# Three loads of row constants, the mask and the biases put behind a gather, a norm started earlier, a flag taken later, and filler matmuls ahead of the input product

## What was changed

The transfers of ln1_g, ln1_b, b2, the mask flags, the attention bias and the convolution's constants leave ScalarE's list and go to SyncE's, after its wait for the second gather: ln1_g and ln1_b ahead of the keys, b2, the flags and the bias after the rows b1, ln2_g and ln2_b, the convolution's constants at the end. GpSimd takes the norm's root between the second and the third gather, and its addition of b_in after the normed rows. VectorE makes the normed rows z0 ahead of what waits for g_init; its reductions for the flag move to the hidden layer's rows, as do TensorE's transposes for it. TensorE gets filler matmuls in four places. Waits that are not in the diff are as they were, among them that of VectorE at L811, `dve.wait_ge(ld["ld_rowf"], 48)`, ahead of the gain ln1_g; each of three transfers (ln1_g, ln1_b, b2) adds 16 to that semaphore.

```diff
@@ SyncE
             load_weight(sp, 0)
             sp.wait_ge(ld["gather1"], 16)
+            for i, n in enumerate(("ln1_g", "ln1_b")):
+                sp.dma_start(row_d[:, 2 + i, :], T[n].partition_broadcast(P)).then_inc(ld["ld_rowf"], 16)
             sp.dma_start(Krow[0:KW, :, :], T["k"][TAIL_AT:KEYS, :].rearrange("(t p) d -> p t d", p=KW)).then_inc(ld["ld_k"], 16)
             load_weight(sp, 1)
             sp.dma_start(c2[:, DECAYS:], T["c2"][:, DECAYS:]).then_inc(ld["ld_c2"], 16)
             sp.dma_start(row_h[:, 0, :], T["b1"].partition_broadcast(P)).then_inc(ld["ld_b1"], 16)
             for i, n in enumerate(("ln2_g", "ln2_b")):
                 sp.dma_start(row_h[:, 1 + i, :], T[n].partition_broadcast(P)).then_inc(ld["ld_rowh"], 16)
+            sp.dma_start(row_d[:, 4, :], T["b2"].partition_broadcast(P)).then_inc(ld["ld_rowf"], 16)
+            sp.dma_start(mcol_i[:, 0:TILES_AHEAD], T["mcol"][:, 0:TILES_AHEAD]).then_inc(ld["ld_mflag"], 16)
...
+            sp.dma_start(battn[:, :], T["b_attn"].partition_broadcast(P)).then_inc(ld["ld_battn"], 16)
             sp.dma_start(mtail_i[:, :], T["mrow"][TAIL_AT:KEYS].partition_broadcast(P)).then_inc(ld["ld_mrow"], 16)
...
             load_weight(sp, 3)
+            sp.dma_start(convw[:, :, :], T["conv_w"]).then_inc(ld["ld_conv"], 16)
+            sp.dma_start(convb[:, :], T["conv_b"]).then_inc(ld["ld_conv"], 16)
@@ GpSimd
+            def gather(k):
+                n = WIN[k]
+                g.indirect_dma_start(C[0:n, k, :], None, T["ctx"], bass.IndirectOffsetOnAxis(ap=idx[0:n, k:k + 1], axis=0)).then_inc(ld[f"gather{k}"], 16)
             pool.wait_ge(sem["idx"], 1)
-            for k, n in enumerate(WIN):
-                g.indirect_dma_start(C[0:n, k, :], None, T["ctx"], bass.IndirectOffsetOnAxis(ap=idx[0:n, k:k + 1], axis=0)).then_inc(ld[f"gather{k}"], 16)
+            gather(0)
+            gather(1)
             rsqrt(1, rq0[:, :], r0[:, :])
-            pool.wait_ge(ld["ld_x"], 16)
+            gather(2)
             pool.wait_ge(ld["ld_rowx"], 32)
+            pool.wait_ge(sem["z0"], NT)
             g.tensor_tensor(XB[:, :, :], X[:, :, :], b_in.unsqueeze(1).broadcast_to([P, NT, D]), ALU.add).then_inc(sem["XB"], 1)
...
@@ ScalarE
-            act.dma_start(mcol_i[:, 0:TILES_AHEAD], T["mcol"][:, 0:TILES_AHEAD]).then_inc(ld["ld_mflag"], 16)
...
             act.dma_start(row_d[:, 0, :], T["b_in"].partition_broadcast(P)).then_inc(ld["ld_rowx"], 16)
             act.dma_start(row_d[:, 1, :], T["g_init"].partition_broadcast(P)).then_inc(ld["ld_rowx"], 16)
-            for i, n in enumerate(("ln1_g", "ln1_b", "b2")):
-                act.dma_start(row_d[:, 2 + i, :], T[n].partition_broadcast(P)).then_inc(ld["ld_rowf"], 16)
-            act.dma_start(battn[:, :], T["b_attn"].partition_broadcast(P)).then_inc(ld["ld_battn"], 16)
-            act.dma_start(convw[:, :, :], T["conv_w"]).then_inc(ld["ld_conv"], 16)
-            act.dma_start(convb[:, :], T["conv_b"]).then_inc(ld["ld_conv"], 16)
@@ VectorE
-            dve.wait_ge(ld["ld_rowx"], 32)
-            step(V_.tensor_scalar(gin[:, :], g_init, float(np.exp(np.float32(LOGP))), None, ALU.mult))
-            dve.wait_ge(ld["ld_mflag"], 64)
-            V_.tensor_reduce(mcol[:, 0:1], mcol_i[:, 0:AHEAD], AX.X, ALU.max).then_inc(sem["mcol"], 1)
-            V_.tensor_reduce(mcol[:, 1:2], mcol_i[:, AHEAD:], AX.X, ALU.max).then_inc(sem["mcol"], 1)
             dve.wait_ge(sem["rstd"], 1)
             for t in range(NT):
                 V_.tensor_scalar(z0[:, t, :], X[:, t, :], mv0[:, t, 0:1], rq0[:, t:t + 1], ALU.subtract, ALU.mult).then_inc(sem["z0"], 1)
+            dve.wait_ge(ld["ld_rowx"], 32)
+            step(V_.tensor_scalar(gin[:, :], g_init, float(np.exp(np.float32(LOGP))), None, ALU.mult))
...
@@ TensorE
+            keep_busy(14, 4)
             pe.wait_ge(ld["ld_decays"], 16)
...
+            keep_busy(6, 6)
+            pe.wait_ge(sem["rstd"], 1)
+            keep_busy(4, 6)
             pe.wait_ge(sem["set0"], IDENT)
...
             last.then_inc(sem["z0T_ps"], 1)
+            keep_busy(9, 6)
             pe.wait_ge(sem["zT0"], 2)
...
-            pe.wait_ge(sem["mcol"], 2)
-            for i in range(2):
-                last = TR(bank(0)[0:1, (1 + i) * P:(2 + i) * P], mcol[:, i:i + 1], ident)
-            last.then_inc(sem["mcol_ps"], 1)
...
                 if t == 0:
-                    pe.wait_ge(sem["flag"], 1)
                     weight_sum(0)
```

More of the change, by code:

```diff
@@ L341, in _ @@
                 sp.dma_start(row_h[:, 1 + i, :], T[n].partition_broadcast(P)).then_inc(ld["ld_rowh"], 16)
+            sp.dma_start(row_d[:, 4, :], T["b2"].partition_broadcast(P)).then_inc(ld["ld_rowf"], 16)
+            sp.dma_start(mcol_i[:, 0:TILES_AHEAD], T["mcol"][:, 0:TILES_AHEAD]).then_inc(ld["ld_mflag"], 16)
+            sp.dma_start(mcol_i[:, TILES_AHEAD:AHEAD], T["mrow"][TILES_AHEAD * P:TAIL_AT].partition_broadcast(P)).then_inc(ld["ld_mflag"], 16)
+            sp.dma_start(mcol_i[:, AHEAD:AHEAD + 3], T["mrow"][TAIL_AT:THREES].rearrange("(p a) -> p a", a=3)).then_inc(ld["ld_mflag"], 16)
+            sp.dma_start(mcol_i[:, AHEAD + 3:FLAGS], T["mrow"][THREES:KEYS].partition_broadcast(P)).then_inc(ld["ld_mflag"], 16)
+            sp.dma_start(battn[:, :], T["b_attn"].partition_broadcast(P)).then_inc(ld["ld_battn"], 16)
             sp.dma_start(mtail_i[:, :], T["mrow"][TAIL_AT:KEYS].partition_broadcast(P)).then_inc(ld["ld_mrow"], 16)
@@ L388, in _ @@
                 rsqrt(2 + k, rp[0:n, k:k + 1], rin[0:n, k:k + 1])
-            pool.wait_ge(ld["ld_battn"], 16)
-            g.tensor_scalar(nbattn[:, :], battn[:, 0:1], -1.0, 0.0, ALU.mult, ALU.add).then_inc(sem["g_step"], 1)
             rsqrt(5, rc1[:, :], r1[:, :])
@@ L403, in _ @@
             rsqrt(RSTD2[0], rc2[:, 0:1], r2[:, 0:1])
+            pool.wait_ge(ld["ld_battn"], 16)
+            g.tensor_scalar(nbattn[:, :], battn[:, 0:1], -1.0, 0.0, ALU.mult, ALU.add).then_inc(sem["g_step"], 1)
             pool.wait_ge(ld["ld_mrow"], 16)
@@ L468, in _ @@
             act.dma_start(gres[:, :], T["g_res"]).then_inc(ld["ld_gres"], 16)
-            act.dma_start(mcol_i[:, 0:TILES_AHEAD], T["mcol"][:, 0:TILES_AHEAD]).then_inc(ld["ld_mflag"], 16)
-            act.dma_start(mcol_i[:, TILES_AHEAD:AHEAD], T["mrow"][TILES_AHEAD * P:TAIL_AT].partition_broadcast(P)).then_inc(ld["ld_mflag"], 16)
-            act.dma_start(mcol_i[:, AHEAD:AHEAD + 3], T["mrow"][TAIL_AT:THREES].rearrange("(p a) -> p a", a=3)).then_inc(ld["ld_mflag"], 16)
-            act.dma_start(mcol_i[:, AHEAD + 3:FLAGS], T["mrow"][THREES:KEYS].partition_broadcast(P)).then_inc(ld["ld_mflag"], 16)
             act.dma_start(row_d[:, 0, :], T["b_in"].partition_broadcast(P)).then_inc(ld["ld_rowx"], 16)
             act.dma_start(row_d[:, 1, :], T["g_init"].partition_broadcast(P)).then_inc(ld["ld_rowx"], 16)
-            for i, n in enumerate(("ln1_g", "ln1_b", "b2")):
-                act.dma_start(row_d[:, 2 + i, :], T[n].partition_broadcast(P)).then_inc(ld["ld_rowf"], 16)
-            act.dma_start(battn[:, :], T["b_attn"].partition_broadcast(P)).then_inc(ld["ld_battn"], 16)
-            act.dma_start(convw[:, :, :], T["conv_w"]).then_inc(ld["ld_conv"], 16)
-            act.dma_start(convb[:, :], T["conv_b"]).then_inc(ld["ld_conv"], 16)
             def weight_abs(i):
@@ L786, in _ @@
                 V_.scalar_tensor_tensor(U[0:n, k, :], C[0:n, k, 0:D], rinv[0:n, k:k + 1], gin[0:n, :], ALU.mult, ALU.mult).then_inc(sem["U"], 1)
[L788 to L791, removed]
             dve.wait_ge(sem["XB"], 1)
@@ L839, in _, with live_counts, live_tail @@
             weight_scale(1)
+            def live_counts():
+                dve.wait_ge(ld["ld_mflag"], 64)
+                V_.tensor_reduce(mcol[:, 0:1], mcol_i[:, 0:AHEAD], AX.X, ALU.max).then_inc(sem["mcol"], 1)
+                V_.tensor_reduce(mcol[:, 1:2], mcol_i[:, AHEAD:], AX.X, ALU.max).then_inc(sem["mcol"], 1)
+            def live_tail():
+                dve.wait_ge(sem["mcol_ps"], 1)
+                step(V_.tensor_reduce(mflag[0:1, :], bank(5)[0:1, P:3 * P].rearrange("p (a n) -> p a n", a=2), AX.X, ALU.max))
+                settled()
+                V_.tensor_tensor(flag[0:1, 0:1], mflag[0:1, 1:2], mflag[0:1, 0:1], ALU.is_gt).then_inc(sem["flag"], 1)
             def hidden(t):
@@ L1023, in _ @@
             weight_clip_half(1, 0)
+            live_counts()
             negative_mean(1)
@@ L1028, in _ @@
             weight_clip_half(1, 1)
+            live_tail()
             quantized2(0)
@@ L1369, in _ @@
             keep_busy(16, 5)
+            pe.wait_ge(sem["mcol"], 2)
+            for i in range(2):
+                last = TR(bank(5)[0:1, (1 + i) * P:(2 + i) * P], mcol[:, i:i + 1], ident)
+            last.then_inc(sem["mcol_ps"], 1)
             pe.wait_ge(sem["sc2"], 1)
-            keep_busy(12, 5)
+            keep_busy(12, 6)
             pe.wait_ge(sem["t2"], 1)
-            keep_busy(9, 5)
+            keep_busy(9, 6)
             turned2(0)
```

(1 more changed line is left out.)

## The program it belongs to

```
# block 1: norm, input product, plus decayed sums of context rows
h   = rmsnorm(layernorm(x), g_res) @ W_in.T + b_in
hp  = rmsnorm(ctx, g_init)[..., :256]          # rows are picked by the positions that patch lengths give
x   = x + h + depool(hp, patch_lens)           # decays exp(-dt) along the context rows
# block 2: feed-forward with 8-bit activations and ternary weights
a   = layernorm(layernorm(x), ln1_g, ln1_b)
a   = gelu(quant(a) @ ternary(w1).T + b1)
a   = layernorm(a, ln2_g, ln2_b)
x   = x + quant(a) @ ternary(w2).T + b2
# block 3: attention over the context rows with a mask of keys;  block 4: feed-forward with a convolution
x   = x + softmax(q @ k.T + b_attn + mask) @ v
x   = x + ffn_conv(x)
```

## Baseline

| what | before |
|---|---|
| time, median of 3 (lowest to highest) | 142.85 us (142.03 to 144.55) |
| the profiled execution's own time | 141.93 us |
| its span, slowest core | 140.2 us (cores: 136.9 to 140.2) |
| TensorE matmul busy | 100.3 us (72%) |
| VectorE busy | 97.0 us (69%) |
| ScalarE busy | 74.8 us (53%) |
| GpSimd busy | 41.6 us (30%) |
| DMA moved | 9.91 MB; the 16 engines are busy to about 49 us |
| chain that ended last, by engine | PE 40%, DVE 32%, ACT 9%, DMA 6%, ACTq 6% |

### Profiler output for the unedited kernel

One profiled execution on the slowest core, in us unless ns is written; L12 is line 12 of the kernel. 1 busy time (PEld: TensorE's weight loads), 2 busy tenths in 40 slices (PEclk: granted clock), 3 DMA queues, 4 the chain that ended last, 5 costly groups with the idle time before them and its releaser, 6 DMA issues.

```text
span 140.2 us, 2397 instructions; the slowest of 8 cores (136.9 to 140.2 us)
## 1 busy us (share of the span) xinstructions
PE 100.3 (72%) x844; PEld 68.5 (49%) x845; DVE 97.0 (69%) x273; ACT 74.8 (53%) x140; POOL 41.6 (30%) x64
## 2 busy tenths in 40 slices
PE   0134939981389397497799998999998778484580
PEld 0024227531226296384566766667574665273360
DVE  1857253699968988969559669376773784999940
ACT  0002628559888279982846649634545105464550
POOL 6006735002085931139615002015100011662000
PEclk9999999999559959959999999999999999779999
DMA  3568753999999500000000000000000000000002
GB/s 80 97 162 277 133 141 88 257 215 343 242 254 237 175 7 0 0 2 5 0 0 0 0 7 0 0 0 5 0 0 0 0 5 0 0 2 0 0 14 80
DMA packets 7909, 9.91 MB, mean 71 GB/s; under 512 B 1828, under 2 KB 6852, under 8 KB 7892
## 3 DMA queue, kind: packets, MB, share of 16 engines
q1 hardware_dynamic: 5556, 8.14, 21.7%
q10 hardware_dynamic: 2144, 0.98, 3.7%
q0 software_dynamic: 192, 0.59, 1.3%
HBM read 9.44 MB, written 0.26 MB: 69 GB/s over the span
## 4 chain that ended last, share of the span: by engine, by line
PE 40%; DVE 32%; ACT 9%; DMA 6%; ACTq 6%; issue 4%; POOL 1%; DVEq 0%
PE banks L1468 8%; DMA row_d<-in_g_init 6%; PE banks L1449 5%; ACTq L473 4%; PE banks L1232 4%; PE banks L1171 3%; PE banks L1247 3%; DVE q L890 2%; DVE arena L1122 2%; PE banks L1305 2%; PE banks L1433 2%; DVE arena L1097 2%; DVE arena L868 2%; PE banks L1431 2%; ACT arena L552 2%
## 5 line engine op out<-in xcount | busy, mean ns | idle before, releaser
L1171 PE MATMUL banks<-ones 128*128 128x128 bf16 x255 | 20.3, 236 | 7.2 <-DVE arena L868 2.0
L1171 PEld LDWEIGHTS banks<-ones 128*128 128x128 bf16 x255 | 17.1, 107 | 9.5 <-DVE arena L868 2.2
L1468 PE MATMUL banks<-arena,V 100*32 100x128 f32 x128 | 16.9, 275 | 0.1
L615 ACT ACTIVATE arena<-banks 100x512 f32<-100x512 f32 (+1 forms) x17 | 9.7, 571 | 12.7 <-PE banks L1449 12.6
L1468 PEld LDWEIGHTS banks<-arena,V 100*32 100x32 f32 x128 | 12.7, 109 | 3.1 <-issue 2.8
L378 POOL TENSOR_TENSOR rc<-r,halfpow 128x1 f32<-128x1 f32 (+3 forms) x6 | 4.2, 705 | 32.9 <-DVE r L1064 12.3
L606 ACT ACTIVATE arena<-arena,mn 128x400 f32<-128x400 f32 (+1 forms) x17 | 10.6, 624 | 5.9 <-DVE mn L1097 5.8
L1097 DVE CUSTOM_DVE_ANT_0 arena<-banks,masktail 128x400 f32<-128x400 f32 (+1 forms) x17 | 9.6, 566 | 4.6 <-PE banks L1433 3.9
L1449 PE MATMUL banks<-ident,arena 128*100 128x128 f32 (+1 forms) x68 | 10.6, 278 | 0.1
L1449 PEld LDWEIGHTS banks<-ident,arena 128*100 128x100 f32 (+1 forms) x68 | 6.6, 128 | 3.6 <-issue 2.0
L499 ACT ACT_TABLE_LOAD x1 | 1.3, 1283 | 13.2 <-issue 13.2
(11 more groups left out here) (236 smaller groups left out, 245.6 us busy)
## 6 DMA issues: line engine op xcount, KB each, us to landing
staged<-in_w SPq DMA_DIRECT2D x4, 1024.0 KB, 13.6
row_h<-in_b SPq DMA_DIRECT2D x1, 512.0 KB, 11.0
row_h<-in_ln_g SPq DMA_DIRECT2D x1, 512.0 KB, 10.8
row_h<-in_ln_b SPq DMA_DIRECT2D x1, 512.0 KB, 12.4
Krow<-in_k SPq DMA_DIRECT2D x1, 400.0 KB
V<-in_v SPq DMA_DIRECT2D x1, 400.0 KB
KTtail<-in_kT SPq DMA_DIRECT2D x1, 400.0 KB, 16.9
X<-in_x SPq DMA_DIRECT2D x1, 384.0 KB, 10.1
```

The source lines that it names most:

```text
L615: A.activation(ET[0:kw, i % 2, 0:b - a, 0:n], bank(4 + i % 2)[0:kw, 0:(b - a) * P].rearrange("p (a n) -> p a n", n=P)[:, :, 0:n], ACT.Copy ...
L1171: M(bank(i)[:, 0:P], ones16[:, :], ones16[:, :], start=True, stop=True)
L1468: last = M(o, v[:, h * DH:(h + 1) * DH], ET[0:kw, i % 2, j - a, :], start=first, stop=final)
```

## Expected

Up to the first feed-forward block one chain, not a busy engine, bounds the kernel. The gain starts 4.4 to 6.4 us later for b2, about 1 us is taken back: about +4.2 us, 147.0 us, between 144.4 and 149.2.

## On the chip

Change in run time: +4.7%.

The changed kernel is slower: 148.94 us median (147.83 to 151.79) against 143.70 us (142.03 to 145.39) of the kernel before in the same comparison. The ratio is 1.0467, with a 95% interval of 1.0402 to 1.0532; on the 142.85 us of the start that is about 6.7 us. The profiled execution took 148.75 us with a span of 146.9 us.

The account below looks back on a forecast made before the run.

Parts of the forecast that it names:

- The wait for b2: Ahead of gain ln1_g on VectorE: b2, behind ln2_b on SyncE's queue, lands at 36.3 to 38.3 us, gain 4.4 to 6.4 later.
- the 2 to 4 us that were allowed: On SyncE's queue: the second gather, with less beside it, comes 2 to 4 us earlier.
- the 16.5 + 2 us that the rate of before gave: SyncE's queue to b2: 16.5 us for about 3.1 MB before, about 2 us more for 384 KB of added rows.
- An earlier start of the chain: Ahead of gain ln1_g: normed rows 2.1 us earlier, most of 1.9 us won on the product; gain ready about 28.5 us.
- The sum: Whole kernel: the later gain less about 1 us taken back, about +4.2 us, giving 147.0 us.
- the term of about 1 us taken back: After the gain: other engines' work done by then stalls nothing later, so about 1 us is won back.
- The way to the other side: SyncE's queue, freed early, lands b2 before 28.5 us; the whole 3.4 us kept, about 139.4 us; chance of faster 0.09.

## Review

### Why the prediction was right in kind and too small in size

The main cause: VectorE's wait ahead of the gain ln1_g counts three transfers, and the change put the third, b2, on a queue with about 3.3 MB ahead of it. On the slowest core of the profile VectorE then stood idle for 6.9 us until b2 landed at 37.7 us, and the gain started 5.8 us later than the 31.9 us of before. With b2 alone moved in the kernel before, the time rose by a ratio of 1.0522 (1.0445 to 1.0599), as much as with the whole change (1.0467, 1.0402 to 1.0532); with b2 alone counted apart in the changed kernel, it took 142.22 us beside 142.66 before.

- **The wait for b2, forecast to end at 36.3 to 38.3 us:** right on the slowest core, 37.7 us, but by luck: two errors cancelled in it. The second gather came 4.8 us earlier (17.01 for 21.80 us), more than the 2 to 4 us that were allowed; the queue from there to b2 took 20.7 us, more than the 16.5 + 2 us that the rate of before gave. b2 follows ln2_b, which stands ahead of it on the queue, by 0.3 us. The Trainium skill says, in "DMA: Bandwidth & Descriptors", section "Queues, rings and completion order", that each DMA engine consumes its descriptors in ring order, though completions need not keep that order; the landings of ln2_b at 37.4 us and of b2 at 37.7 us agree. On each of the eight cores the gain started when b2 had landed, between 34.9 and 39.2 us, and on two of them within the forecast.
- **An earlier start of the chain, forecast at 28.5 us for the gain if nothing held it:** the steps were right as far as the product (normed rows at 15.43 us for a forecast 15.1; product 2.95 us for 4.95), and wrong behind it. On the slowest core the last step of the statistics started at 30.6 us in place of 31.8, because the keys landed at 26.4 us, as late as before, and a subtraction on them stands between the first and the second tile of rows on VectorE. With b2 counted apart the gain started at a median of 31.0 us over the cores, and with the keys first on the queue as well at 29.0, with a time of 139.25 us, ratio 0.9714 (0.9634 to 0.9794). This miss cost the forecast nothing, since the wait for b2 covered it.
- **The sum, +4.2 us, and 147.0 us:** too small; it was +6.7 us by the ratio, or 149.5 us on the 142.85 us of the start. The step that failed is the term of about 1 us taken back for work of other engines that is done by the time b2 lands. It measured about nothing: on seven cores the stretch from the gain to the end took 104.9 to 106.5 us before and 105.0 to 105.7 after (0.3 us less on average), so a later start is a later end. On the slowest core, 6, it was 109.2 us after 108.3, a loss of 0.9 us in place of the 1 us back; with the start's 5.8 us that is the 6.7 us between the two spans. Of the 2.5 us that the sum fell short, this term makes 1.9; the start, 5.8 us later for the 5.4 in the middle of the forecast, makes 0.4, and the sum itself, which its own terms put at 4.4 and not 4.2, makes 0.2.
- **One core taken for the kernel:** the sum was worked out on core 6 alone, and the time is that of the slowest of eight. From profile to profile the median of the eight spans rose by 3.4 us (138.0 to 141.4), less than the sum, and the longest by 6.7. In four executions of the changed kernel the slowest core ended 3.2 to 7.6 us behind the median core, in ten of the kernel before 1.3 to 3.0. With b2 counted apart it was still 1.7 to 5.9, so the wait for b2 is not shown to be what sets the cores apart. The windows of 10 us from the first score products of attention on core 6 (sum of each engine's busy time, granted clock, DMA share, GB/s), in the changed kernel

```profile
68.00:78.00 10.00, 9.30 (x56) 5.84 (x56) 5.33 (x13) 5.35 (x12) 6.38 (x4) 0.64 0.00 1
```

and in the kernel before

```profile
62.00:72.00 10.00, 7.88 (x62) 4.84 (x63) 5.80 (x14) 5.33 (x12) 6.48 (x4) 0.96 0.01 2
```

show one part of it: a granted clock of 0.64 in place of 0.96 there, fewer matmuls (56 for 62) in more busy time. The late gain is not needed for it: with b2 counted apart, two cores whose VectorE never stood for b2 had 0.64 in the same stretch and took 109.2 and 109.7 us from the gain to the end. Nor are the fillers ahead of the input product: without them two cores took 109.0 us. What lowered the clock on those cores and not on the others stays open, and so does what made core 6 the longest by this stretch already before (108.3 us), where the clock was 0.96.
- **The way to the other side, b2 landing before 28.5 us at 139.4 us:** did not come about; b2 landed at 37.7 us, 9 us behind that.

### What to carry to other kernels

When a transfer moves behind others, look for every wait that counts it, not only for the instruction that reads its data: a wait for the full count of a semaphore that three loads share holds the first reader until the last of them has landed, here for 6.9 us on a row that it does not read. Split the count, or keep the loads of one count together. And when a chain is shortened ahead of a point, ask which load comes next into an engine's fixed order behind it: here the keys, issued 4 us earlier on the slowest core (17.85 for 21.80 us), landed no earlier (26.4 for 26.2) until they were put first on the queue.

### What the runs showed of the hardware

The granted clock of the page does not tell all of TensorE's pace. On core 6 the twelve matmuls of the input product took a median of 634 ns each without the filler matmuls ahead of it and 379 ns with them, while the granted clock of the stretch from 16 to 22 us is 1.00 (the level of 2.4 GHz) in both. The fillers do not decide it on every core: with them six cores had 379 ns and two 518 and 609, without them seven had 634 and one 379. The first of these two windows is of the kernel without fillers:

```profile
16.00:22.00 6.00, 5.25 (x16) 3.52 (x14) 1.75 (x9) 4.24 (x11) 3.65 (x5) 1.00 0.31 61
```

and this of the changed kernel:

```profile
16.00:22.00 6.00, 5.13 (x32) 3.41 (x31) 2.88 (x12) 4.61 (x10) 3.96 (x5) 1.00 0.33 77
```

The landing of the last transfer on a long queue differs widely between cores: with b2 alone moved, VectorE's gain waited for it until 33.2 us on one core and 41.8 us on another, and the slowest core makes the time. Part of that is the start of the queue: SyncE issued b2 at 21.9 us on the first of these cores and at 26.1 on the other, behind the gather that it waits for; the rest is the way from issue to landing, 11.3 and 15.7 us.
